# Smaller, spread-out weight casts in DRAM, and two input tiles loaded ahead of the C tiles

## The chip, the cores and the metric

The kernel runs on all 8 cores of one Trainium2 chip. Each core computes one of the 8 sequences of the batch from its own copy of the same weights; nothing passes between cores. The metric is the device time of the slowest core in microseconds. The kernel before takes 2375.83 us (median of 3 runs, 2374.01 to 2378.96).

## What is computed

One layer of a network on x of shape (8, 2048, 1024), in float32. The first half is a selective state-space block behind a layer norm, the second a gated feed-forward block with ternary weights behind another:

```
n  = layernorm(x)
xz = n @ W_in.T;  x_ssm, z = split(xz)                 # W_in 4096 x 1024
B, C = x_ssm @ W_B.T, x_ssm @ W_C.T                    # 16 states
dt = softplus(x_ssm @ W_dt.T + b_dt)                   # W_dt 2048 x 2048
h[t] = exp(dt[t] * A) * h[t-1] + dt[t] * B[t] * x_ssm[t];   y[t] = sum over states of h[t] * C[t]
x1 = x + ((y + D * x_ssm) * silu(z)) @ W_out.T * sigmoid(gate)      # W_out 1024 x 2048
q  = act_quant(layernorm(x1))
out = x1 + bitlinear(silu(bitlinear(q, w_gate)) * bitlinear(q, w_up), w_down)   # 1024 <-> 4096
```

`bitlinear` rounds the activations to 8-bit integers by row, and the weights to -1, 0, 1 by the mean of their absolute values over the whole matrix.

## The kernel before

**Tiling.** The sequence is cut into 4 chunks (`ch`) of 512 positions; the 2048 inner channels into 16 tiles (`c`) of 128. For each chunk, each tile and each of 16 states there is one scan instruction of VectorE (`scan`, line 1421) over 128 channels x 512 positions: 1024 scans in all. Around each scan ScalarE makes the decay (`a_t`, line 1062), TensorE the input term (`u_ps`, line 1630), GpSimd multiplies the states by C (`hc`, line 1023), and TensorE sums over the states (`y_ps`, line 1615). After 16 scans GpSimd gates the sum with silu(z) (`yb`, line 1038). `H_t`, `a_t` and `hc` are rings of 6 tiles, so the scans can lead GpSimd by up to 6.

**Slots.** The order of everything is written out ahead of the run as a table by slot: slot t holds scan t for 0 <= t < 1024, and slots from -80 on hold what must come before. Each engine, and SyncE (SP), which issues nearly all DMAs, goes through its own list in slot order and stops at each semaphore wait. A slot number is an order, not a time. TensorE's matmuls for later or earlier chunks are put between the scans: x and z of the next chunk, dt of the tile two ahead (needed in slot 16c - 30 or so), the feed-forward of the chunk before.

**Casts.** The weights arrive in float32 and are used in bfloat16. GpSimd issues DMAs that convert on the way (`cast`, from line 981; the list is `CASTS`, line 436): `x` is W_in's first half into SBUF (`wx0`), `first` the first two tiles of W_dt into the ring `wF`; `dt`, `z` and `o` go from DRAM to DRAM, to `wdt_s`, the second half of `win_s`, and `wout_s`. The `dt` casts take 256 rows (two tiles; 1 MB written), the `z` casts 512 rows (four tiles; 1 MB), the two `o` casts 512 rows of twice the width (2 MB). A cast waits for the landing of the cast three before it. From DRAM, SP loads single tiles into the rings `wF` (5 tiles) and `wI` (3 tiles): `w_load`, line 754, is put 24 or 20 slots ahead of the tile's use, and for chunk 0 not before the slot after its cast; it waits at line 764 (dt), 768 (o) or 791 (z) for the whole cast that holds its tile. `wx_store` writes `wx0` back to DRAM in four DMAs of 1 MB in slots -2, 5, 12 and 19.

**Start.** The input comes in tiles of 128 positions. Tiles 0 to 3 are normalized and turned ahead of slot 0 and make chunk 0. Tiles 4 to 7 (for chunk 1) use the two buffers of `xt`: tile 6 may be loaded once tile 4 is normalized (`ln1`), tile 7 once tile 5 is. In SP's list stand, in this order: x tile 4 (slot -34), x tile 5 (-32), the load of tile 2 of W_dt (-14), `bc_store` of B and C of chunk 0 (-13), the first z tile (-12), the C tiles broadcast to 128 partitions, `c_load` 0 and 1 (-11, -10), x tile 6 (-10), `c_load` 2 (-9) and 3 (-8), x tile 7 (-8), W_dt tile 3 and z tile 1 (-4), the two `firststore` (-3, -2), `wxstore` 0 (-2), `wxstore` 1 (5), z tile 2 (7), W_dt tile 4 (11), `zstore` of the first z tile and `wxstore` 2 (12), `zload` of it (14). VectorE's statistics of x tile 6 stand in slot 0 ahead of scan 0, those of tile 7 in slot 4.

**The ternary weights.** From slot 54 on the feed-forward weights are read in pieces of 128 x 1024 (`pf`, a ring of 7, line 917), 11 slots ahead of their use, one piece per 67/32 slots. A first pass (`abs`, line 1158) sums the absolute values of `w_g` and `w_u`; from slot 188 the second pass reads them again, rounds them (VectorE, line 1405), takes the sign (ScalarE, line 1171) into `p8a`, a ring of 4 tiles, and SP stores each tile (line 926) three slots later; the sign of a piece waits for the store of the piece four before it.

Of the kernel before, what the change touches and what calls it, by code (L numbers as in the profile page):

```python
# [19 lines left out]
EC, DC = E // 128, D // 128  # L20
SL = EC * N
END = NCH * SL
BEGIN, STOP = -80, END + 220
# [168 lines left out]
PARTS, _t = [], BEGIN  # L192
# [54 lines left out]
def put(engine, t, *what):  # L247
    AT[engine].setdefault(t, []).append(what)
# [16 lines left out]
for _key in FINAL:  # L265
    _t = EVICT[_key][1]
# [52 lines left out]
XT = []  # L319
for _tg in range(2):  # L320
    XT.append(("n", _tg, BEGIN, BEGIN + 2 + 2 * _tg))
XT += [("n", 4, -34, -20), ("n", 5, -32, -17), ("n", 6, -10, 0), ("n", 7, -8, 4)]
for _tg in range(8, 16):
    XT.append(("n", _tg, (_tg - 6) * N + 2, (_tg - 6) * N + 10))
for _p in range(NCH):
    _o1 = EVICT["o", _p, 0, 1][1]
    _t = EVICT["d", _p - 1, 1, 1][1] + 2 if _p else SL + 6
# [4 lines left out]
    _t = EVICT["u", _p, 7, 1][1] + 4  # L332
    if _p == 0:
        _t = max(_t, SL + 154 + 31 * 15 // 8 + 4)
    XT += [("d", 4 * _p + i, _t + i, 0) for i in range(2)]
    _t = EVICT["d", _p, 0, 1][1] + 3
# [82 lines left out]
for _p in range(NCH - 1):  # L419
    for _g in range(4):  # L420
        _t = (_p + 1) * SL + (_g + 3 if _g < 3 else 10)
# [4 lines left out]
for _k in range(NCH * EC):  # L426
    put("dve", _k * N + N + 3, "yev", _k)
    put("pool", _k * N + N + 3, "gate", _k)
    if _k < DIRECT:
# [4 lines left out]


CASTS = ([(BEGIN + i, "x", i) for i in range(8)]
         + [(BEGIN + 8, "first", 0), (BEGIN + 9, "first", 1),
            (BEGIN + 10, "dt", 1), (BEGIN + 11, "z", 0)]
         + sorted([(32 * j - 62, "dt", j) for j in range(2, 8)]
                  + [(10 * j - 6, "z", j) for j in range(1, 4)]  # L440
                  + [(SL - 44 + 16 * j, "o", j) for j in range(2)]))
CAST = {c[1:]: i for i, c in enumerate(CASTS)}
CAST_AT = {c[1:]: c[0] for c in CASTS}
for _i, _c in enumerate(CASTS):
    put("pool", _c[0], "cast", _i)
for _j in range(4):
    put("sp", -2 + 7 * _j, "wxstore", _j)


def tile_of(key, s):  # L450
# [17 lines left out]
for _t, (_key, _s) in PARTS:  # L468
    _r, _w = tile_of(_key, _s)
# [6 lines left out]
for _r, _size, _lead in (("F", RF, 24), ("I", RI, 20)):  # L476
    for _i, _w in enumerate(RING[_r]):
        _t = max(NEED[_w] - _lead, BEGIN + 20)
        if _w[0:2] == ("wdt", 0) and _w[2] < 2:
            assert _i == _w[2]  # L480
            put("sp", -3 + _i, "firststore", _i)
            continue
        if _w[1] == 0 and _w[0] in ("wdt", "wz"):
            _t = max(_t, CAST_AT[_w[0][1:], _w[2] // (2 if _w[0] == "wdt" else 4)] + 1)
        if _w[0:2] == ("wd", 0):
            _t = max(_t, PREP[-1][3] + 4)
        if _w[0:2] == ("wu", 0):
            _t = max(_t, PREP[NP0 - 1][3] + 6)
        if _i >= _size:
            _done = DONE[RING[_r][_i - _size]][0]  # L490
            _t = max(_t, _done + (3 if NEED[_w] - _done > 8 else 1))
        assert _t < NEED[_w], (_w, _t, NEED[_w])
        put("sp", _t, "wload", _r, _i)
# [27 lines left out]
def build_program():  # L521
# [6 lines left out]
    w_in = given("w_in", [32 * 128, 1024])  # L528
    w_dt = given("w_dt", [16 * 128, 2048])
    w_out = given("w_out", [8 * 128, 2048])  # L530
# [12 lines left out]
    win_s = kept("win_s", [32 * 128, 1024], BF16)  # L543
# [152 lines left out]
    def sync_program(sp):  # L696
# [56 lines left out]
        def w_load(ring, i):  # L753
            w = RING[ring][i]
            if ring == "F":
                if i >= RF:
                    sp.wait_ge(s_part, DONE[RING["F"][i - RF]][1])
                    if i - RF < 2:
                        sp.wait_ge(s_wdst, 32)
                dst = blk(wF, i % RF, 2048)  # L760
                if w[0] == "wdt":
                    ch, c = w[1:]
                    if ch == 0:
                        sp.wait_ge(s_cast[CAST["dt", c // 2]], 16)
                    src = wdt_s[c * 128:c * 128 + 128, :]
                elif w[0] == "wo":
                    p, h, d, s = w[1:]
                    if p == 0:
                        sp.wait_ge(s_cast[CAST["o", d]], 16)
                    src = wout_s[(d * 4 + s) * 128:(d * 4 + s) * 128 + 128, :]  # L770
                else:
                    m = ("wg", "wu", "wd").index(w[0])
                    j = w[3] if m < 2 else w[3] * 4 + w[4]
                    if w[1] == 0:
                        if m < 2:
                            for s in s_pst0:
                                sp.wait_ge(s, 16 * 8 * (m + 1))
                        else:
                            for s in s_pst1:
                                sp.wait_ge(s, 16 * 8)  # L780
                    dst = dst.bitcast(FP8)
                    src = wq_s[m][j * 128:j * 128 + 128, :]
                sp.dma_start(out=dst, in_=src).then_inc(s_wf[i % RF], 16)
            else:
                if i >= RI:
                    sp.wait_ge(s_part, DONE[RING["I"][i - RI]][1])
                ch, c = w[1:]
                if w[0] == "wx":
                    sp.wait_ge(s_wxst[c // 4], 16)
                elif ch < 2:  # L790
                    sp.wait_ge(s_cast[CAST["z", c // 4]], 16)
                r = (c + (EC if w[0] == "wz" else 0)) * 128
                sp.dma_start(out=blk(wI, i % RI, 1024), in_=win_s[r:r + 128, :]
                             ).then_inc(s_wi[i % RI], 16)
# [95 lines left out]
                         ).then_inc(s_outst[tg % 2], 16)  # L890

        def wx_store(j):
            for i in (2 * j, 2 * j + 1):
                sp.wait_ge(s_cast[CAST["x", i]], 16)
            sp.dma_start(out=win_s[j * 512:j * 512 + 512, :]
                         .rearrange("(c p) f -> p c f", p=128),
                         in_=wx0[:, j * 4096:j * 4096 + 4096]
                         .rearrange("p (c f) -> p c f", c=4)).then_inc(s_wxst[j], 16)

        def p_load(i):  # L900
            m, j = PREP[i][1:3]
            if i < RP:
                sp.wait_ge(s_wxst[i // 2], 16)
                sp.wait_ge(s_part, part_value(("x", 1, EC - 1)))
            elif i == NP1:
                sp.wait_ge(s_ln2, 4)
                for s in s_x1st:
                    sp.wait_ge(s, 32)
                for b, s in enumerate(s_nbst):
                    sp.wait_ge(s, nb_value(NB_TERN - 1 - (NB_TERN + 1 + b) % 2))  # L910
            before = PBEFORE[i]
            if before is not None and PREP[before][0] == "abs":
                sp.wait_ge(s_pabs, abs_value(before))
            elif before is not None:
                sp.wait_ge(s_psgn, tern_index(before) + 1)
            rows = slice(j // 4 * 128, j // 4 * 128 + 128)
            sp.dma_start(out=pbuf(i),
                         in_=w_ffn[m][rows, j % 4 * 1024:j % 4 * 1024 + 1024]
                         ).then_inc(s_pl[PBUF[i]], 16)
# [55 lines left out]
    def gpsimd_program(gp):  # L975
# [6 lines left out]
        def cast(i):  # L982
            kind, j = CASTS[i][1:]
            if i == 0:
                for s in s_xl + s_x0:
                    gp.wait_ge(s, 16)
            elif (kind, j) == ("dt", 2):
                gp.wait_ge(s_actev, ACT_ORD["wt", 0, 1])
            if i >= 3 and CASTS[i - 3][1] == "first":
                gp.wait_ge(s_first[CASTS[i - 3][2]], 16)  # L990
            elif i >= 3:
                gp.wait_ge(s_cast[i - 3], 16)
            if kind == "x":
                gp.dma_start(out=wx0[:, j * 2048:j * 2048 + 2048]
                             .rearrange("p (c f) -> p c f", c=2),
                             in_=w_in[j * 256:j * 256 + 256, :]
                             .rearrange("(c p) f -> p c f", p=128)
                             ).then_inc(s_cast[i], 16)
                return
            if kind == "first":  # L1000
                gp.dma_start(out=blk(wF, j, 2048), in_=w_dt[j * 128:j * 128 + 128, :]
                             ).then_inc(s_first[j], 16)
                return
            if kind == "z":
                r, dst, src = slice(2048 + j * 512, 2048 + j * 512 + 512), win_s, w_in
            elif kind == "dt":
                r, dst, src = slice(j * 256, j * 256 + 256), wdt_s, w_dt
            else:
                r, dst, src = slice(j * 512, j * 512 + 512), wout_s, w_out
            rows = 2 if kind == "z" else 1  # L1010
            gp.dma_start(out=dst[r, :].rearrange("(b a r) f -> a b (r f)", a=16, r=rows),
                         in_=src[r, :].rearrange("(b a r) f -> a b (r f)", a=16, r=rows)
                         ).then_inc(s_cast[i], 16)
# [678 lines left out]
```

## Time and profile before

| | |
|---|---|
| median of the runs | 2375.83 us (2374.01 to 2378.96) |
| the profiled execution | 2374.42 us, of which 2372.5 us are the span of its slowest core |
| spans of the 8 cores | 2353.2 to 2372.5 us |
| VectorE busy | 1867.4 us (79% of the span) |
| TensorE busy | 1880.2 us (79%) |
| ScalarE busy | 1541.1 us (65%) |
| GpSimd busy | 1313.9 us (55%) |
| DMA, queue of SP | 421.09 MB, 60.2% of 16 engines |
| DMA, queue of GpSimd (the casts) | 21.10 MB, 6.6% |

The profile is of the slowest core. Times are us from the start of its span. In the trace, `xt<-x` is the load of an input tile, `wdt_s<-w_dt`, `win_s<-w_in` and `wout_s<-w_out` are the dt, z and o casts (the trace writes `wx` for `wx0`), `wF<-wdt_s` the load of a W_dt tile. A line with "SPq" or "POOL ... DMA_DIRECT2D" shows the issue of a DMA, not its transfer; the landing is given apart.

### The profile page before, as it was taken

What the parts mean: (1) busy time and instruction counts of PE and PEld (TensorE: products, weight loads), DVE (VectorE), ACT (ScalarE), POOL (GpSimd) and SP (SyncE); (2) the same over time, 40 slices, a digit from 0 to 9 for tenths busy, and PEclk for the clock granted to TensorE, in tenths of its full rate; (3) what the DMA queues carried; (4) which work ended last, traced back from release to release, by engine and by line L of the source; (5) the groups of instructions that cost most, each with busy time, mean ns of one, the idle gap of its engine ahead of it and who ended that gap; (6) DMA issues with size and microseconds to landing.
All of it is one profiled execution on the core that took longest, in us unless ns stands there. A gap on an engine that the chain in (4) does not pass through costs nothing.

```text
span 2372.5 us, 34653 instructions; the slowest of 8 cores (2353.2 to 2372.5 us)
## 1 busy us (share of the span) xinstructions
PE 1880.2 (79%) x9115; PEld 901.7 (38%) x9270; DVE 1867.4 (79%) x2048; ACT 1541.1 (65%) x2545; POOL 1313.9 (55%) x1118
## 2 busy tenths in 40 slices
PE   6577677645587787778899888888886989887998
PEld 2233333212243343334344444444443444443444
DVE  2658888968787687989979999987889999895451
ACT  3559999856676897878446687885445777442550
POOL 1357767745565455456666666666665666671000
PEclk9798788766698999889999999999998999998999
DMA  9987989797787765986866535546565364655443
GB/s 161 181 175 202 260 245 255 195 199 191 257 266 235 218 215 165 223 245 190 218 217 185 170 123 154 157 119 164 190 214 137 116 164 139 173 194 174 149 136 125
DMA packets 297021, 444.42 MB, mean 187 GB/s; under 512 B 157056, under 2 KB 201472, under 8 KB 296832
## 3 DMA queue, kind: packets, MB, share of 16 engines
q1 hardware_dynamic: 290176, 421.09, 60.2%
q0 software_dynamic: 6656, 21.10, 6.6%
q8 instruction: 83, 1.36, 0.2%
q14 instruction: 106, 0.87, 0.1%
HBM read 378.68 MB, written 82.44 MB: 194 GB/s over the span
## 4 chain that ended last, share of the span: by engine, by line
PE 39%; DVE 18%; DMA 14%; ACT 11%; issue 10%; DVEq 4%; SPq 2%; POOL 1%; ACTq 0%; POOLq 0%
DVE H_t L1421 11%; PE ps L1578 9%; PE ps L1604 5%; PE u_ps L1630 4%; PE ps L1522 4%; PE ps L1505 4%; PE y_ps L1615 4%; ACT a_t L1062 3%; PE ps L1590 3%; DMA wdt_s<-w_dt 2%; PE u_ps L1578 2%; DMA wq_s<-p8a 2%; DMA sz_s<-szev 2%; DMA pf<-w_u 2%; ACT L1197 2%
## 5 line engine op out<-in xcount | busy, mean ns | idle before, releaser
L1023 POOL TENSOR_TENSOR hc<-H_t,Cb 128x512 bf16<-128x512 f32 x1024 | 1225.8, 1203 | 773.5 <-DVE H_t L1421 767.2
L1421 DVE TENSOR_TENSOR_SCAN H_t<-a_t,h_state,u_ps 128x512 f32<-128x512 f32 x1024 | 1253.1, 1264 | 111.1 <-PE u_ps L1630 79.3
L1062 ACT ACTIVATE a_t<-dtb,A_all 128x512 f32<-128x512 bf16 x1024 | 680.3, 713 | 162.2 <-DVE H_t L1421 162.0
L1630 PE MATMUL u_ps<-diag,wT 128*128 128x256 bf16 x2048 | 340.6, 294 | 261.3 <-DVE H_t L1421 260.5
L1578 PE MATMUL ps<-wF,xqF 128*128 128x512 fp8e4 x1736 | 424.7, 393 | 65.0 <-ACT gu L1130 39.2
L1630 PEld LDWEIGHTS u_ps<-diag,wT 128*128 128x128 bf16 x2048 | 199.7, 103 | 459.1 <-issue 359.2
L1615 PE MATMUL y_ps<-hc,ident 128*128 128x512 bf16 x941 | 311.3, 407 | 65.1 <-POOL hc L1023 51.0
L1578 PEld LDWEIGHTS ps<-wF,xqF 128*128 128x128 bf16 x1736 | 171.2, 100 | 266.1 <-issue 98.4
L1505 PE MATMUL ps<-xs,wF 128*128 128x512 bf16 x997 | 249.2, 393 | 3.7 <-ACT xs L1092 0.8
L1056 ACT COPY h_state<-H_t 128x2 f32<-128x2 f32 x384 | 72.1, 188 | 246.4 <-DVE H_t L1421 244.5
L1604 PE MATMUL ps<-wF,q2F 128*128 128x512 fp8e4 x768 | 182.4, 386 | 0.7 <-DMA wF<-wq_s 0.5
L1522 PE MATMUL ps<-xnF,wI 128*128 128x512 bf16 x621 | 157.3, 397 | 12.8 <-ACT szev L1124 8.6
L1615 PEld LDWEIGHTS y_ps<-hc,ident 128*128 128x128 bf16 x1024 | 95.3, 100 | 180.7 <-issue 96.3
L1505 PEld LDWEIGHTS ps<-xs,wF 128*128 128x128 bf16 x1024 | 103.3, 101 | 112.5 <-issue 18.0
L1325 DVE SCALAR_TENSOR_TENSOR gu<-ps,suam,gu 128x512 bf16<-128x512 f32 x112 | 82.8, 739 | 73.2 <-PE ps L1578 71.7
L1201 ACT ACT_TABLE_LOAD x105 | 134.7, 1283 | 1.9
L1197 ACT ACT_TABLE_LOAD x105 | 134.7, 1283 | 1.7
L1590 PE MATMUL ps<-wF,ybr 128*128 128x512 bf16 x417 | 111.8, 408 | 3.0 <-ACT xs L1092 1.7
L1604 PEld LDWEIGHTS ps<-wF,q2F 128*128 128x128 bf16 x768 | 75.9, 99 | 79.9 <-issue 5.5
L1158 ACT ACTIVATE pf<-pf 128x1024 f32<-128x1024 f32 x96 | 100.2, 1044 | 0.1
L1522 PEld LDWEIGHTS ps<-xnF,wI 128*128 128x128 bf16 x640 | 63.9, 101 | 84.0 <-issue 26.2
L1072 ACT ACTIVATE spt<-ps,bcap 128x512 f32<-128x512 f32 x64 | 43.5, 679 | 80.3 <-PE ps L1505 78.7
(145 smaller groups left out, 1710.0 us busy)
## 6 DMA issues: line engine op xcount, KB each, us to landing
wF<-wq_s SPq DMA_DIRECT2D x192, 512.0 KB, 4.1
pf<-w_g SPq DMA_DIRECT2D x64, 512.0 KB, 7.8
pf<-w_u SPq DMA_DIRECT2D x64, 512.0 KB, 7.9
wF<-wout_s SPq DMA_DIRECT2D x64, 512.0 KB, 5.1
wF<-wdt_s SPq DMA_DIRECT2D x62, 512.0 KB, 5.8
wI<-win_s SPq DMA_DIRECT2D x81, 256.0 KB, 5.4
pf<-w_d SPq DMA_DIRECT2D x32, 512.0 KB, 5.4
xt<-x SPq DMA_DIRECT2D x28, 512.0 KB, 5.9
```

The lines of the kernel that those rows point to most:

```text
L1023: gp.tensor_tensor(blk(hc, t % RC), blk(H_t, t % RH), blk(Cb, t % N), ALU.mult).then_inc(s_hc, 1)
L1062: sc.activation(blk(a_t, tau % RA), blk(dtb, k % 3), ACTF.Exp, scale=A_all[:, tau % SL:tau % SL + 1]).then_inc(s_exp, 1)
L1197: sc.preload_act_table_set("silu_and_others")
L1201: sc.preload_act_table_set("natural_log_exp_and_others")
L1421: ve.tensor_tensor_scan(blk(H_t, tau % RH), blk(a_t, tau % RA), u_tile(tau), h_state[:, at:at + 1], ALU.mult, ALU.add).then_inc(s_scan, 1)
L1505: m = te.matmul(b0[:, :], blk(wt, k, 128), blk(xs, ch % 2 * EC + k), start=(k == 0), stop=(k == EC - 1))
L1522: m = te.matmul(b0[:, :], blk(wt, k, 128), blk(src, k), start=(k == 0), stop=(k == DC - 1))
L1578: m = te.matmul(b0[:, :], xqF[:, at:at + 128], blk(wt, k), start=(k == 0), stop=(k == DC - 1))
L1590: m = te.matmul(ps[BANK[key][j]][:, :], ybr[:, at:at + 128], blk(wt, k), start=(s == 0 and k == 0), stop=(s == 3 and k == 3))
L1604: m = te.matmul(ps[BANK[key][j]][:, :], q2[:, at:at + 128], blk(wt, s % 2 * 4 + k), start=(s == 0 and k == 0), stop=(s == 7 and k == 3))
L1615: m = te.matmul(y_ps[:, :], ident[:, :], blk(hc, tau % RC), start=(tau % N == 0), stop=(tau % N == N - 1))
L1630: m = te.matmul(u_ps[:, at:at + 256], blk(wT[k % 3], b, 128), diag[:, dg:dg + 256], start=True, stop=True)
```

## The change

It edits the tables and the five functions that follow them.

- `dt` casts: 14 of 128 rows (tiles 2 to 15) in slots 16c - 56, in place of 7 of 256 rows in slots -70 and 32j - 62. The wait of a cast on ScalarE's copy of the second `wT` stays on the one that begins with tile 4.
- `z` casts: 16 of 128 rows, the first in slot -70, the others in slots 16c - 30, in place of 4 of 512 rows in slots -69, 4, 14 and 24.
- `o` casts: 8 of 128 rows in slots 144, 156, ..., 228, in place of 2 of 512 rows in slots 212 and 228.
- Each cast has its own semaphore, and a load waits for the cast of its own tile. The slots of the `w_load`s follow their uses as before; all are later than their casts.
- `wx_store`: 8 DMAs of 512 KB in slots 0, 4, ..., 28; two share a semaphore, and who waits for it waits for both.
- x tiles 6 and 7: loads in slots -16 and -14 (from -10 and -8), so ahead of the load of W_dt tile 2, `bc_store` and the C tiles; their statistics in slots 2 and 6 (from 0 and 4).

The number of casts goes from 23 to 48; the bytes and the rows of a packet stay.

```diff
-XT += [("n", 4, -34, -20), ("n", 5, -32, -17), ("n", 6, -10, 0), ("n", 7, -8, 4)]
+XT += [("n", 4, -34, -20), ("n", 5, -32, -17), ("n", 6, -16, 2), ("n", 7, -14, 6)]
...
 CASTS = ([(BEGIN + i, "x", i) for i in range(8)]
-         + [(BEGIN + 8, "first", 0), (BEGIN + 9, "first", 1),
-            (BEGIN + 10, "dt", 1), (BEGIN + 11, "z", 0)]
-         + sorted([(32 * j - 62, "dt", j) for j in range(2, 8)]
-                  + [(10 * j - 6, "z", j) for j in range(1, 4)]
-                  + [(SL - 44 + 16 * j, "o", j) for j in range(2)]))
+         + [(BEGIN + 8, "first", 0), (BEGIN + 9, "first", 1), (BEGIN + 10, "z", 0)]
+         + sorted([(16 * c - 56, "dt", c) for c in range(2, EC)]
+                  + [(16 * c - 30, "z", c) for c in range(1, EC)]
+                  + [(144 + 12 * j, "o", j) for j in range(8)]))
...
-for _j in range(4):
-    put("sp", -2 + 7 * _j, "wxstore", _j)
+for _j in range(8):
+    put("sp", 4 * _j, "wxstore", _j)
...
-            _t = max(_t, CAST_AT[_w[0][1:], _w[2] // (2 if _w[0] == "wdt" else 4)] + 1)
+            _t = max(_t, CAST_AT[_w[0][1:], _w[2]] + 1)
...
-                        sp.wait_ge(s_cast[CAST["dt", c // 2]], 16)
+                        sp.wait_ge(s_cast[CAST["dt", c]], 16)
...
-                        sp.wait_ge(s_cast[CAST["o", d]], 16)
+                        sp.wait_ge(s_cast[CAST["o", 4 * d + s]], 16)
...
-                    sp.wait_ge(s_wxst[c // 4], 16)
+                    sp.wait_ge(s_wxst[c // 4], 32)
                 elif ch < 2:
-                    sp.wait_ge(s_cast[CAST["z", c // 4]], 16)
+                    sp.wait_ge(s_cast[CAST["z", c]], 16)
...
         def wx_store(j):
-            for i in (2 * j, 2 * j + 1):
-                sp.wait_ge(s_cast[CAST["x", i]], 16)
-            sp.dma_start(out=win_s[j * 512:j * 512 + 512, :]
+            sp.wait_ge(s_cast[CAST["x", j]], 16)
+            sp.dma_start(out=win_s[j * 256:j * 256 + 256, :]
                          .rearrange("(c p) f -> p c f", p=128),
-                         in_=wx0[:, j * 4096:j * 4096 + 4096]
-                         .rearrange("p (c f) -> p c f", c=4)).then_inc(s_wxst[j], 16)
+                         in_=wx0[:, j * 2048:j * 2048 + 2048]
+                         .rearrange("p (c f) -> p c f", c=2)).then_inc(s_wxst[j // 2], 16)
...
-            elif (kind, j) == ("dt", 2):
+            elif (kind, j) == ("dt", 4):
...
-                r, dst, src = slice(2048 + j * 512, 2048 + j * 512 + 512), win_s, w_in
+                r, dst, src = slice(2048 + j * 128, 2048 + j * 128 + 128), win_s, w_in
             elif kind == "dt":
-                r, dst, src = slice(j * 256, j * 256 + 256), wdt_s, w_dt
+                r, dst, src = slice(j * 128, j * 128 + 128), wdt_s, w_dt
             else:
-                r, dst, src = slice(j * 512, j * 512 + 512), wout_s, w_out
+                r, dst, src = slice(j * 128, j * 128 + 128), wout_s, w_out
```

## Rows read from the trace of the kernel before

**Rows 1.** Chain of waits, to 130 us: start, length, what.

```profile
48.26 15.40 DMA wdt_s<-w_dt
64.14 10.29 DMA bc_s<-BCsb
75.38 10.51 DMA xt<-x
91.51 22.39 DMA wdt_s<-w_dt
114.37 21.00 DMA sz_s<-szev
```

**Rows 2.** SP in order of time: start, length, line, DMA issued.

```profile
74.49 0.80 SPq L821 DMA_DIRECT2D Cb<-bc_s  x2
```

**Rows 3.** VectorE in order of time, waits in brackets.

```profile
61.81 0.81 DVE L1252 TENSOR_SCALAR nb<-xt,lnc 128x1024 bf16<-128x1024 f32 x1 [3.06 <-ACT lnc L1152]
...
73.22 1.43 DVE L1390 TENSOR_TENSOR diag<-mask,BT 128x256 int32<-128x256 int32 x4 [0.19 <-issue]
85.98 0.69 DVE L1235 BATCH_NORM_STATS2 st<-xt 128x6 f32<-128x512 f32 x1 [11.33 <-DMA xt<-x]
```

**Rows 4.** GpSimd in order of time, waits in brackets.

```profile
51.18 0.57 POOL L1011 DMA_DIRECT2D win_s<-w_in  x1 [2.33 <-DMA wF<-w_dt]
89.24 2.33 POOL L1023 TENSOR_TENSOR hc<-H_t,Cb 128x512 bf16<-128x512 f32 x2 [37.49 <-DVE H_t L1421]
...
94.71 0.61 POOL L1011 DMA_DIRECT2D win_s<-w_in  x1
...
111.53 0.60 POOL L1011 DMA_DIRECT2D win_s<-w_in  x1
...
138.24 1.15 POOL L1038 TENSOR_TENSOR yb<-ysum,szb 128x512 bf16<-128x512 f32 x1 [16.64 <-DMA szb<-sz_s]
...
437.08 1.16 POOL L1038 TENSOR_TENSOR yb<-ysum,szb 128x512 bf16<-128x512 f32 x1
...
465.99 1.61 POOL L1038 TENSOR_TENSOR yb<-ysum,szb 128x512 bf16<-128x512 f32 x1
...
501.01 1.15 POOL L1038 TENSOR_TENSOR yb<-ysum,szb 128x512 bf16<-128x512 f32 x1
...
547.15 1.33 POOL L1038 TENSOR_TENSOR yb<-ysum,szb 128x512 bf16<-128x512 f32 x1
```

**Rows 5.** DMA issues by kind, 465 to 500 us: count, KB each, us to landing.

```profile
pf<-w_g SPq DMA_DIRECT2D x6, 512.0 KB, 22.8
wout_s<-w_out POOLq DMA_DIRECT2D x1, 2048.0 KB, 25.6
wq_s<-p8a SPq DMA_DIRECT2D x6, 128.0 KB, 22.4
```

**Rows 6.** The same, 410 to 440 us.

```profile
wq_s<-p8a SPq DMA_DIRECT2D x4, 128.0 KB, 4.8
```

**Rows 7.** Waits of ScalarE, 460 to 535 us: total, times, longest.

```profile
ACT p8a L1171 <- DMA wq_s<-p8a: 27.3, 6, 9.5
```

**Rows 8.** DMA queues and issues, 330 to 380 us: packets, MB, share of 16 engines.

```profile
q1 hardware_dynamic: 6044, 11.30, 78.0%
q0 software_dynamic: 272, 1.05, 13.6%
...
pf<-w_u SPq DMA_DIRECT2D x14, 512.0 KB, 8.7
```

**Rows 9.** DMA issues to 700 us.

```profile
wdt_s<-w_dt POOLq DMA_DIRECT2D x7, 1024.0 KB, 17.3
```

**Rows 10.** Line 1011, 158.3 to 158.5 us: one dt cast.

```profile
DMA to landing us min/median/max: 11.3/11.3/11.3
```

**Rows 11.** Waits of SP, 130 to 430 us.

```profile
SPq L764 <- DMA wdt_s<-w_dt: 40.9, 5, 10.9
```

**Rows 12.** Busy time by stretch: PE, PEld, DVE, ACT, POOL, PEclk, DMA share, GB/s.

```profile
350.00:400.00 50.00, 37.17 (x170) 16.89 (x173) 44.73 (x43) 49.51 (x98) 39.90 (x37) 0.82 0.95 253
```

More of the change, by code:

```diff
@@ L902, in p_load @@
             if i < RP:
-                sp.wait_ge(s_wxst[i // 2], 16)
+                sp.wait_ge(s_wxst[i // 2], 32)
                 sp.wait_ge(s_part, part_value(("x", 1, EC - 1)))
```

## The prediction

> **What bounds the kernel now.** I read the 40 slices on the page of the profile first: VectorE has two holes at the start and sits at 7 tenths near 500 us, while from 1000 us on it is at 9 tenths, and the DMA engines are at 8 or 9 tenths for the first 600 us. All that the change touches lies in chunk 0, so I asked there for the chain of waits, then for each engine in order of time, then for landing times by stretch. Three places lose time, and in each a cast is in the way.
>
> First, the start. Scan 0 is ready at about 75 us, when VectorE's last work ahead of it ends, but VectorE then waits 11.3 us for x tile 6, until 85.98 [rows 3]. That tile was issued at 75.4 [rows 1], as it stands in SP's list behind C tiles that SP issues at 74.5 [rows 2]; and those wait for `bc_store`, 32 KB that take 10.3 us [rows 1] because the first z cast (1 MB, issued at 51 [rows 4], behind a dt cast of 1 MB that began at 48.3 [rows 1]) fills the DMA engines until about 74. GpSimd's first `hc` comes at 89.24 [rows 4].
>
> Second, 91 to 138 us. The cast of W_dt tiles 4 and 5 is issued at 91.5 and takes 22.4 us [rows 1]. SP waits for it from its slot 11 on, and behind that wait stands the store of the first z tile: issued at 114.4, it takes 21.0 us for 128 KB [rows 1], since a z cast issued at 94.7, another at 111.5 [rows 4] and 1 MB stores of `wx0` are under way. ScalarE has both `szev` buffers full and GpSimd waits 16.6 us for that tile, until 138.24 [rows 4].
>
> Third, 467 to 530 us. The o casts (2 MB each) take 25.6 us for the first [rows 5]. While it runs, a 128 KB store of `p8a` takes 22.4 us and a piece of `pf` 22.8 [rows 5]; without a cast the store takes 4.8 [rows 6]. A ring of 4 gives a store 8.4 - 3 = 5.4 slots before ScalarE wants its tile back. ScalarE therefore waits 27.3 us for six such stores [rows 7]. The gates of GpSimd, one per 16 slots, show what it costs the scans: 28.9 us from 437.08 to 465.99, then 35.0, then 46.1 to 547.15 [rows 4], so 6.1 + 17.2 = 23.3 us too much.
>
> Between them, from about 200 to 430 us, ScalarE is the bound: 49.5 us busy of 50 [rows 12]. A slot takes (437.08 - 138.24) / 176 = 1.70 us there, by gates 0 and 11 [rows 4].
>
> **The change, part by part.** The sum is against the profiled execution's 2374.4 us (2372.5 us of span); the median of the runs shown is 1.4 us above it, and I add that at the end.
>
> *x tiles 6 and 7 earlier, smaller casts ahead of slot 0.* Tile 7 waits for `ln1` of tile 5, which ends at 62.6 [rows 3], tile 6 for that of tile 4, some 5 us before. So they are issued then, about 18 and 15 us earlier, and both land by about 73. They pass W_dt tile 2, `bc_store` and four C loads. `bc_store` was issued at 64.1 [rows 2] and can't go before ScalarE has made its tile, about then, so it loses nothing, and VectorE no longer waits: scan 0 can start at 75. What is late next is the first C tile. Ahead of slot 0 the casts now write z 0.25 + dt 0.5 + z 0.25 + dt 0.5 = 1.5 MB instead of 2. At the rate of the long cast, 25.6 / 2 = 12.8 us per MB [rows 5], they end at 48.3 + 19 = 67.5, some us later beside the x tiles. I take `bc_store` landed at 70, the C tile at 79 (9 us), and the first `hc` at 79 instead of 89.24: -10. Bounds: -14 (VectorE's own readiness, 75) and -4 (`bc_store` and the C tile take the 10.3 us again and 11 more).
>
> *dt and z casts from slot 0 on.* Before slot 25 they write 1.5 MB (z 2 and 3, dt 4 and 5) instead of 3, and the `wx0` stores ahead of the first `zstore` are three of 512 KB instead of two of 1 MB. But the cast of W_dt tile 4 moves from slot 2 to slot 8, three slots ahead of SP's wait. GpSimd issued the cast of slot 14 at 111.5 [rows 4]; six `hc` of 2.33 / 2 us before, at 104.5, is slot 8; with the 10 us, and VectorE not held by x tile 7 either, at 92. The nearest row for 512 KB is half of 17.3 [rows 9], the far one half of the 22.4 of this very cast [rows 1]; I take 12. So the `zstore` goes at 104 instead of 114.4, takes some 7 us instead of 21, and with the load of 4 us GpSimd has its tile at 116. It gets to that gate at 121.6 - 12 = 109 or so. The wait shrinks from 16.6 to about 7, and the 2 us that I gave for VectorE come on top: -11. Bounds: -17 (the wait gone) and 0 (the small cast brings the same 21 us). A z tile is no new wait there: z tile 2 is cast in slot 2 and loaded in slot 7.
>
> *SP's waits in the middle.* Fourteen dt loads now stand 2 to 4 slots behind their cast (16c - 54 against 16c - 56), and z loads of even tiles 2 to 5. A dt cast of 1 MB takes 11.3 us alone [rows 10] and 17.3 in traffic [rows 9]; half of it 6 to 9. Less 3.4 us of lead SP waits 5 us or so at each, at about 16 places from slot 26 to 188: 80 us in all, against the five of 8.2 us that it had there [rows 11], and each shorter than those. Queued behind it are the `pf` loads, whose lead of 11 slots is 18.7 us against 8.7 of landing [rows 8], the z and y stores and their loads, with about 5 slots. Waits of up to 10.9 us [rows 11] cost ScalarE nothing before, as it was 99% busy. I cost it at 0. If that cover were gone, see the rivals.
>
> *More traffic in slots 144 to 188.* Four o casts and three z casts come into the stretch in which the DMA engines are busiest. By 330 to 380 us the casts' queue takes 13.6% of 50 us for 1.05 MB, 6.5 us per MB, and SP's queue 78.0% [rows 8]. In 44 slots (74 us) the change adds 2 + 0.75 MB, 18 us: 0.78 + 0.12 + 0.24 = 1.14 of what there is. Backlog that way is 10 us; the `pf` lead has 18.7 - 8.7 = 10 us to give. I take +5 (bounds 0 and +15).
>
> *The o casts in the tern pass.* Four of 512 KB in slots 192 to 228 replace two of 2 MB. A store now meets at most some 9 us of cast, so 9 + 4.8 = 13.8 us against 5.4 slots, 9.2 us: up to 4.7 us of wait, at four places, if it falls right behind the cast; half, 9 us, is my value, and it takes in the wait of SP for z tile 14 (cast in slot 194, right behind o tile 4; load in 196), behind which `p8a` stores queue. Of 23.3 us, 14 go: -14. Bounds: -23 and 0.
>
> *The rest.* 25 more casts cost GpSimd 25 x 0.6 us of issue (0.57 to 0.61 for 1 MB, [rows 4]): 15 us over 300, in its gaps; it waits for scans between nearly all groups of `hc`. Four more `wxstore` cost SP 2 us where it is waiting anyway. Both 0 (up to +3).
>
> A rule of the Trainium skill speaks against small casts. By "DMA: Bandwidth & Descriptors", section "Anatomy of one DMA — SWDGE (gpsimd) path", each DMA of this queue has a fixed cost of about 2.0 us; 25 more would be 50 us of it, mostly the wait for the last write's receipt. By the trace 2 MB took 25.6 us and 1 MB 11.3 [rows 5, 10], which leaves no such fixed part beside the data when they are taken as a line, and casts may overlap by three; so by the trace the sum stays, and by the rule SP's waits would grow by up to 2 us each.
>
> Sum: -10 - 11 + 0 + 5 - 14 = -30. 2374.4 - 30 = 2344.4, and with the 1.4 us 2346. After slot 256 every list is as before, so the gain should stand to the end.
>
> **The rivals.** (A) The DMA engines are the bound of the middle. Before, the bytes of the z and o casts were moved in stalls, so to speak for free. The 1.14 above speaks for it; against it that ScalarE waited for no `pf` load there. Then the middle costs the full +15, and the o part gives only 9: -10 - 11 + 15 - 9 = -15, 2361.
>
> (B) The casts were never the price. A store in traffic takes 20 us whatever the size of the casts, as the stores of `wx0` and the `pf` pieces fill the queue; only the x tile's wait goes: -10 + 5 = -5, 2371. For it speaks that at 114 us both kinds were under way; against it the 4.8 us of [rows 6] beside 22.4, with the same `pf` loads.
>
> (C) Slower: SP's waits. Place: dt and z loads right behind their casts, slots 26 to 188. Price: the `pf` loads, z stores and y stores queue behind each. It decides from the point at which a small cast takes over 3.4 + 10 = 13 us, for then wait and landing exceed the 18.7 us of `pf`'s lead. At 17.3 us, as the casts of 1 MB took, each of 12 dt and z places in the `abs` pass would lose 4 us, 48 in all, against the gains of 10 + 11 + 14: +13, 2389. Against it speaks 11.3 us for twice the bytes [rows 10].
>
> (D) All of it: start -14, second stall -17, o casts -20, middle 0: -51, 2325.
>
> **How the numbers follow.** The forecast (2336 to 2356) has 0.50, A and what lies between it and the forecast 0.20, B 0.09, C 0.08, D 0.13. The predicted time is 2346. The range leaves out C and the ends of B and D: 2328 to 2369. A difference of 0.2%, 5 us, is about what a measurement of this kernel can tell from no change. B lies on that edge and gives half to "same"; slower is C alone: faster 0.87, same 0.05, slower 0.08.
>
> **What would show it.** Right: x tile 6 issued before 60 us, no wait of VectorE for it, the first `hc` near 79; the gate's wait for `szb` under 8 us and the gate before 122; the z stores at 5 to 9 us; small casts landing in 6 to 10; ScalarE's wait for `wq_s<-p8a` under 12 us over slots 200 to 240; gates 12 to 14 at about 31 us each. Wrong: waits of ScalarE for `pf` between 200 and 430 us (A), z stores still at 20 us (B), waits of SP at line 764 over 10 us each with ScalarE under 95% busy (C). The forecast is wrong as a whole if chunk 0 ends earlier by its 30 us and the later chunks give it back.

## The result and the profile after

The changed kernel takes 2365.35 us (median of 29 runs) beside 2375.11 for the kernel before, 0.9957 of it, 95% interval 0.9946 to 0.9969: 10 us faster (7 to 13). The forecast was 2346 us, 29 to 30 us faster. In some executions one die runs at a lower clock; the ratios leave them out, and of the profile of e5 below only cores 0 to 3, the other die, are read.

The profiled execution has spans of 2339.5 to 2359.8 us (2348.5 in the mean of the 8 cores; before: 2353.2 to 2372.5, mean 2360.9). The slowest core is now core 5. Lines of `kernel.py` are 1 or 2 lower than before from the functions on.

To see where time went I use the gates of GpSimd, one `yb` instruction per 16 slots, as in [rows 4]. Of the kernel after, GpSimd in order of time (waits in brackets):

```profile
79.77 2.69 POOL L1021 TENSOR_TENSOR hc<-H_t,Cb 128x512 bf16<-128x512 f32 x2 [22.89 <-DMA Cb<-bc_s]
...
111.78 1.16 POOL L1036 TENSOR_TENSOR yb<-ysum,szb 128x512 bf16<-128x512 f32 x1
...
170.87 1.16 POOL L1036 TENSOR_TENSOR yb<-ysum,szb 128x512 bf16<-128x512 f32 x1
...
206.75 1.16 POOL L1036 TENSOR_TENSOR yb<-ysum,szb 128x512 bf16<-128x512 f32 x1
...
380.15 1.16 POOL L1036 TENSOR_TENSOR yb<-ysum,szb 128x512 bf16<-128x512 f32 x1
...
410.65 1.16 POOL L1036 TENSOR_TENSOR yb<-ysum,szb 128x512 bf16<-128x512 f32 x1 [6.16 <-DMA szb<-sz_s]
```

Gate 0 is 26 us earlier than in [rows 4] and waits for nothing; from gate 2 to gate 3 stand 35.9 us, and gate 10 waits for a DMA, which it did not before. The same lines of all 8 cores, as means, give the ledger of the change (length from gate to gate; gate k stands in slot 16k + 19):

| | before | after | difference |
|---|---|---|---|
| first `hc` | 86.0 | 77.5 | -8.5 |
| gate 0 (at) | 134.7 | 110.2 | -24.5 |
| gates 1, 2 | 56.0 | 59.1 | +3.1 |
| gate 3 | 27.6 | 33.8 | +6.2 |
| gates 4, 5, 7 | 83.6 | 84.1 | +0.5 |
| gates 6, 8 | 52.0 | 56.2 | +4.2 |
| gates 9, 10 | 48.9 | 61.6 | +12.7 |
| gates 11, 12 | 60.4 | 64.3 | +3.9 |
| gates 13, 14 | 80.0 | 61.1 | -18.9 |
| gates 15 to 19 | 184.3 | 182.5 | -1.8 |
| gate 19 (at) | 727.5 | 712.9 | -14.6 |

The start gains 24.5 us and the tern pass (the second pass over the ternary weights) 18.9, but between them 30.6 are lost: at gate 12 the changed kernel stands 6 us behind. What it is ahead by at gate 19 it mostly keeps: 13.7 us at the last gate, 63. The spans end 12.4 us apart, the runs 10; with spans 20 us apart from core to core I read nothing into the rest.

ScalarE tells where the middle goes. Waits of ScalarE in the kernel after, 170 to 210 us and then 350 to 410 us (total, times, longest):

```profile
ACT szev L1122 <- DMA sz_s<-szev: 8.5, 2, 6.8
...
ACT pf L1156 <- DMA pf<-w_u: 6.9, 4, 4.4
ACT szev L1122 <- DMA sz_s<-szev: 6.6, 1, 6.6
```

Before, ScalarE of the slowest core waited for no DMA in these stretches, and from 350 to 400 us it was 49.5 us busy of 50 [rows 12]. Now it waits for a z store at gate 3, and for pieces of `pf` and a z store at gates 9 and 10. The DMA queues of the kernel after, 330 to 380 us (packets, MB, share of 16 engines; issues with KB and us to landing):

```profile
q1 hardware_dynamic: 4290, 8.85, 65.9%
q0 software_dynamic: 645, 2.32, 29.8%
...
pf<-w_u SPq DMA_DIRECT2D x13, 512.0 KB, 17.9
...
wout_s<-w_out POOLq DMA_DIRECT2D x2, 512.0 KB, 12.4
...
xt<-x SPq DMA_DIRECT2D x1, 512.0 KB, 21.0
...
sz_s<-szev SPq DMA_DIRECT2D x4, 128.0 KB, 15.3
```

Against [rows 8] the casts' share has gone from 13.6 to 29.8% and that of SP's queue down from 78.0 to 65.9: it moves 8.85 MB where it moved 11.30, and a piece of `pf` lands after 17.9 us instead of 8.7. The lead of such a piece, 11 slots, is 18.7 us. And SP, 130 to 430 us (waits: total, times, longest), against [rows 11]:

```profile
SPq L763 <- DMA wdt_s<-w_dt: 54.0, 8, 9.3
SPq L807 <- DMA sz_s<-szev: 49.6, 5, 15.1
SPq L790 <- DMA win_s<-w_in: 35.6, 5, 10.4
```

So there were two theories for the 27.5 us that gates 3 to 12 lose. **Traffic**: the casts ask for more than the DMA engines have left where they now stand. **Queue**: SP stands at a load whose cast has just been issued, and z stores and `pf` loads behind it in its list are late.

### The profile page after: what moved, and what is told of

It is laid out like the page before. It is cut to its first block, busy times and chain, and to the rows that moved or that the text cites. A ratio compares the mean times of both kernels' runs of the same rounds, so it can differ in the third digit from the quotient of the medians.

```text
span 2359.8 us, 34862 instructions; the slowest of 8 cores (2339.5 to 2359.8 us)
## 1 busy us (share of the span) xinstructions
PE 1899.1 (80%) x9270; PEld 903.0 (38%) x9270; DVE 1880.8 (80%) x2048; ACT 1544.7 (65%) x2545; POOL 1324.8 (56%) x1143
## 3 DMA queue, kind: packets, MB, share of 16 engines
q1 hardware_dynamic: 290240, 421.09, 60.4%
## 4 chain that ended last, share of the span: by engine, by line
PE 42%; DVE 20%; issue 10%; ACT 10%; DMA 10%; DVEq 5%; SPq 3%; POOL 1%; ACTq 0%; POOLq 0%
DVE H_t L1419 12%; PE ps L1576 10%; PE ps L1602 6%; PE ps L1520 5%; PE u_ps L1628 5%; PE ps L1503 4%; PE y_ps L1613 4%; ACT a_t L1060 3%; PE ps L1588 3%; DMA sz_s<-szev 3%; PE u_ps L1576 2%; DMA pf<-w_u 2%; ACT L1195 2%; DMA wq_s<-p8a 1%; DVE diag L1388 1%
## 5 line engine op out<-in xcount | busy, mean ns | idle before, releaser
L1576 PE MATMUL ps<-wF,xqF 128*128 128x512 fp8e4 x1736 | 429.9, 396 | 66.0 <-ACT gu L1128 39.2
L1613 PE MATMUL y_ps<-hc,ident 128*128 128x512 bf16 x1024 | 333.0, 409 | 68.4 <-POOL hc L1021 63.4
L1199 ACT ACT_TABLE_LOAD x105 | 134.7, 1283 | 1.9
L1195 ACT ACT_TABLE_LOAD x105 | 134.7, 1283 | 1.7
L1520 PEld LDWEIGHTS ps<-xnF,wI 128*128 128x128 bf16 x640 | 64.3, 102 | 87.6 <-issue 31.3
```

The lines of the kernel that those rows point to most:

```text
L1195: sc.preload_act_table_set("silu_and_others")
L1199: sc.preload_act_table_set("natural_log_exp_and_others")
L1520: m = te.matmul(b0[:, :], blk(wt, k, 128), blk(src, k), start=(k == 0), stop=(k == DC - 1))
L1576: m = te.matmul(b0[:, :], xqF[:, at:at + 128], blk(wt, k), start=(k == 0), stop=(k == DC - 1))
L1613: m = te.matmul(y_ps[:, :], ident[:, :], blk(hc, tau % RC), start=(tau % N == 0), stop=(tau % N == N - 1))
```

## Experiments

Times are given as ratios to the kernel before in the same jobs; "us" behind one is the ratio times 2375.8. Gate lengths are means over the 8 cores of one profile.

**The o casts later (e1).**

```diff
-                  + [(144 + 12 * j, "o", j) for j in range(8)]))
+                  + [(192 + 8 * j, "o", j) for j in range(8)]))
```

> The changed kernel with the eight o casts in slots 192 + 8j (192 to 248) instead of 144 + 12j. In the changed kernel gates 8, 9 and 10 (slots 131 to 179) take 2.2, 3.6 and 9.1 us more than before, and ScalarE waits 5 to 10 us for pf pieces there. Traffic theory (the o casts fill the DMA engines in slots 144 to 190): ScalarE's waits for pf fall to 0 and gates 9 and 10 go back to some 26.5 and 23 us; the tern pass, gates 11 to 14, takes the whole of the o casts and loses 5 to 10 us of its 19; time about 5 to 8 us below the changed kernel, 2357 to 2361. Queue theory (SP stands behind small dt and z casts and behind z stores, whatever the o casts do): gates 9 and 10 keep at least 9 of their 12.7 us, and the time stays within 3 us of the changed kernel or rises.

0.9928 (0.9902 to 0.9954), 2359 us. Gates 9 and 10 take 26.1 and 23.8 us, 49.9 against 48.9 before and 61.6 after; ScalarE's wait for `pf` in 350 to 455 us falls from 8.2 to 0.1 us, though that for `p8a` stores is 8.6 us (means of the cores; after: 4.5). Gate 12 is back to 28.7. The tern pass has to pay instead, and not as I thought: gate 13 takes 39.6 us and gate 15, which was 41, 47.0, while gate 14 is at 28.5. VectorE waits there (core 5, 455 to 580 us), mostly for the input term at gate 13 and for pieces of `pf` at gate 15:

```profile
DVE pf L1403 <- DMA pf<-w_g: 8.5, 3, 4.7
DVE H_t L1419 <- PE u_ps L1628: 7.9, 1, 7.9
...
DVE pf L1403 <- DMA pf<-w_u: 2.8, 1, 2.8
```

This run also goes some way to tell size from place. Its o casts are small, and all eight stand in the tern pass, as the two large ones did, though from slot 192 on and not 212. Gates 13 to 15 take 115.1 us: 122.7 before, 102.0 after. So small casts with all their bytes in the tern pass gain 8 of the 21 us.

Traffic, as far as gates 9 to 12 go: they lose 0.6 us against before, where the changed kernel lost 16.6. Gates 3, 6 and 8 are untouched (33.9, 28.1, 27.9), so they have another cause.

**The dt and z casts 8 slots earlier (e2).**

```diff
-         + sorted([(16 * c - 56, "dt", c) for c in range(2, EC)]
-                  + [(16 * c - 30, "z", c) for c in range(1, EC)]
+         + sorted([(16 * c - 64, "dt", c) for c in range(2, EC)]
+                  + [(16 * c - 38, "z", c) for c in range(1, EC)]
```

> The changed kernel with every dt and z cast after the first z 8 slots earlier (dt 16c - 64, z 16c - 38), so that SP's loads stand 10 slots behind their casts instead of 2; sizes, o casts and everything else as in the changed kernel. Queue theory (SP is held at the load of a tile whose cast was just issued, and the z stores behind it are late): SP's waits for wdt_s and win_s casts in 130 to 430 us fall from about 100 us to under 10, ScalarE's wait for szev buffers (8 to 18 us by core) to under 4, and the kernel is 8 to 12 us faster than the changed one: 2353 to 2357. Traffic theory: the waits of SP go, but the z stores still land in 7 to 20 us and ScalarE still waits for them; time within 3 us of the changed kernel (2362 to 2368).

0.9907 (0.9890 to 0.9924), 2354 us, the best so far and within what the queue theory gave. Of SP's waits, 130 to 430 us, these are left:

```profile
SPq L807 <- DMA sz_s<-szev: 39.7, 5, 12.6
...
SPq L763 <- DMA wdt_s<-w_dt: 4.0, 1, 4.0
```

Gates 6 and 8 are at 26.1 and 25.7, as before: here the queue theory holds, with 4 us. Gate 12 takes 31.1 instead of 32.6 and gate 13 28.9 instead of 30.8. But gate 3 stays at 32.9 with ScalarE's wait of 6.9 us for z stores, which the queue theory had wanted gone, and gates 9 and 10 take 27.6 and 33.1, 60.7 in sum, with ScalarE still waiting 10.4 us for `pf` (mean of the cores, 350 to 455 us). So each theory holds in a place of its own, traffic at gates 9 and 10 and queue at gates 6 and 8; gate 3 is explained by neither run. The first `hc` comes at 82.4 here, 4.9 us later than in the changed kernel, and gate 0 at 110.7 all the same.

**The o casts as before (e3).** The changed kernel with two o casts of 512 rows in slots 212 and 228.

> The changed kernel with the o casts as in the kernel before: two of 2 MB in slots 212 and 228. Traffic theory: gates 8 to 12 lose only 0 to 4 us against before instead of 18.8, and gates 13 and 14 are again 33 and 46 us, so the two effects cancel (18.9 against about 16) and the time is 2362 to 2369, as the changed kernel. If the small dt and z casts are what costs in the middle, gates 8 to 12 stay some 10 us or more longer than before and the time is 2372 to 2380, no better than before.

0.9971 (0.9952 to 0.9989), 2369 us. Gates 8 to 12 lose 2.6 us against before; gates 13 and 14 take 34.1 and 43.5 us, and ScalarE waits there, 455 to 550 us, as in [rows 7]:

```profile
ACT p8a L1169 <- DMA wq_s<-p8a: 24.4, 5, 11.0
```

In the changed kernel that wait is 6.2 us. The two large o casts in the tern pass make it. That it is their size more than their place e1 shows for this wait: with all eight small casts in the tern pass it is 6.3 us in the same stretch and 13.9 from 350 to 580 us, where the kernel before has 26.8 (means of the cores).

**x tiles 6 and 7 alone (e4).** The kernel before with their loads in slots -16 and -14.

> The kernel before with only x tiles 6 and 7 in slots -16 and -14 (statistics in 2 and 6). The changed kernel has its first hc 8.5 us and gate 0 24.5 us earlier than before (means of the cores). If the x tile's place is what starts the scans earlier, the first hc comes 5 to 8 us earlier here too, near 79 us (the 1 MB z cast still delays the C tiles some), and gate 0 by the same 5 to 8, as the 22 us cast of tiles 4 and 5 and the 21 us z store stay: time 2367 to 2371. If the smaller casts are what starts them earlier, the first hc comes under 3 us earlier and the time is that of the kernel before.

0.9991 (0.9976 to 1.0006): not told from no change, and below both of the sizes that I had written down for the x tile. The first `hc` comes 4.2 us earlier, gate 0 only 2.0. GpSimd in order of time:

```profile
82.86 2.71 POOL L1023 TENSOR_TENSOR hc<-H_t,Cb 128x512 bf16<-128x512 f32 x2 [31.82 <-DMA Cb<-bc_s]
...
133.84 1.15 POOL L1038 TENSOR_TENSOR yb<-ysum,szb 128x512 bf16<-128x512 f32 x1 [23.43 <-DMA szb<-sz_s]
```

With x tile 6 there, the C tile is what the first `hc` waits for, and what it gains is waited away at gate 0 (23.4 us instead of 16.6), as the z store behind the 1 MB cast still lands when it did.

**The four o casts of the abs pass moved to where the engines are free (e5).**

```diff
-                  + [(144 + 12 * j, "o", j) for j in range(8)]))
+                  + [(18 + 8 * j if j < 4 else 148 + 12 * j, "o", j) for j in range(8)]))
```

> The kernel of e2 (dt and z casts 8 slots earlier) with the first four o casts in slots 18, 26, 34, 42 and the other four in 196, 208, 220, 232, none in 144 to 190. Traffic theory (an o cast costs what the DMA engines have not to spare where it stands; in the kernel before they were 67% busy from 140 to 200 us): gates 9 and 10 go from 27.6 and 33.1 us back to 26 and 23, gates 1 to 4 keep their length within 3 us in sum, ScalarE's waits for pf in 350 to 455 us go from 10 to 0, and the time falls by 8 to 12 us from e2: 2342 to 2347. Rival (an o cast costs some 2 us wherever it stands, as a fixed part per cast or through its writes): the loss moves to gates 1 to 4, 6 us or more there, and the time stays within 4 us of e2.

0.9908 (0.9874 to 0.9942), 2354 us and not the 2342 to 2347 expected; the interval is too wide to tell it from e2. The trace does, by cores 0 to 3 of both: gates 9 and 10 at 26.6 and 22.6 us (e2: 27.0 and 33.4), gates 13 and 14 at 28.5 and 29.1, gates 1 to 4 at 120.8 in sum (e2: 120.0), and ScalarE waits for no `pf` in 350 to 455 us. Gate 14 comes 12.7 us earlier than in e2. The spans are 2317.0 to 2331.1, in e2 2330.8 to 2344.5.

**No cast in slots 40 to 62 (e6).** In e2's kernel the cast of W_dt tile 7 to slot 36, z tile 5 to 38, z tile 6 to 64.

> The kernel of e2 with the casts of W_dt tile 7 and z tile 5 in slots 36 and 38 and of z tile 6 in 64, so that none stands in slots 40 to 62, where SP issues the first burst of pf pieces. Gate 3 takes 32.9 us in e2 and 33.8 in the changed kernel, 27.6 before, with a wait of ScalarE for a szev buffer of 5 to 6 us. If the casts in that stretch delay the z stores, the wait goes and gate 3 takes 28 to 29 us: 2350 to 2353. If the burst itself (7 pieces of 512 KB) is what the z stores stand behind, gate 3 stays over 31 us and the time within 2 us of e2 (2352 to 2357).

0.9894 (0.9876 to 0.9912), 2351 us. Gate 3 takes 27.5 us (27.6 before), and ScalarE's wait for z stores in 160 to 210 us is this:

```profile
ACT szev L1122 <- DMA sz_s<-szev: 0.5, 1, 0.5
```

In slots 48 to 55 SP issues seven pieces of `pf`, 3.5 MB at once. Before, no cast stood in slots 40 to 62; the change puts three there (40, 50 and 56). Casts beside that burst are the 6.2 us of gate 3; the burst alone, as before and here, costs nothing. Gate 6, where two of the moved casts now stand close together, takes 27.5 us (e2: 26.1).

**The stores of wx0 whole (e7).**

> The changed kernel with the stores of wx0 as before: four of 1 MB in slots -2, 5, 12 and 19. Cast theory: the start was gained by the smaller casts; gate 0 stays within 3 us of 110.2 and the time within 4 of the changed kernel. Store theory: the first z store stood behind 2 MB of wx0 stores and not behind casts; gate 0 goes back by 8 us or more (118 to 128), and the time by as much.

0.9962 (0.9944 to 0.9979), the changed kernel's time; the first `hc` at 77.9, gate 0 at 111.5 (110.2). Halving these stores gives at most 1 us here.

**Small z casts in the old slots (e8).**

> The changed kernel with its sixteen z casts of 128 rows at the slots of the four old ones: tiles 1 to 3 in -69 to -67, 4 to 7 in slot 4, 8 to 11 in 14, 12 to 15 in 24. Sizes as in the changed kernel, bytes by slot as before. Size theory (a small cast lets others through): first hc 77 to 80 and gate 0 110 to 116 as in the changed kernel. Volume theory (what counts is the 1.5 MB of z weights that moved behind slot 34): gate 0 goes back to 120 to 134, and the first hc by some 4 us, to 81. In the middle both expect gates 6 and 8 to be as before (26 us), as SP's z loads no longer stand right behind their casts; that is 3 to 6 us given back.

0.9970 (0.9954 to 0.9986). The first `hc` comes at 81.0, gate 0 at 125.3: 60% of the way back. But GpSimd was held as well, by the rule that a cast waits for the one three before it. Its waits, 85 to 130 us:

```profile
POOL win_s L1009 <- DMA win_s<-w_in: 15.4, 2, 11.4
```

So small pieces in the old amount don't give the start, but whether the DMA engines or GpSimd at its own casts lose it, this run leaves open. Two more things came out. Gates 6 and 8 stay at 28.2 and 28.1 with no wait of SP for a z cast, against what I had written. And gates 9 and 10 take 26.6 and 24.3 us with all eight o casts in their new slots: without the z casts beside them the o casts cost 2 us there.

**The dt casts alone 8 slots earlier (e10).**

> The changed kernel with only its dt casts 8 slots earlier (16c - 64); z casts as in the changed kernel. In the changed kernel gates 6 and 8 take 28.2 and 28.0 us (before: 26.2, 25.8), with z casts all done early still 28.2 and 28.1, with both 8 slots earlier 26.1 and 25.7. If it is SP's wait at the dt loads that costs these 2 us each, both go to 26; if either wait is enough (z or dt), both stay above 27.5. SP's waits for wdt_s in 140 to 350 us fall from 47 to under 5, those for win_s stay near 24. Time: 3 to 6 us below the changed kernel if dt, within 2 if not.

0.9953 (0.9936 to 0.9970): no gain over the changed kernel. Gates 6 and 8 take 27.2 and 27.0, half of the way, so neither alternative as written. Of the SP waits, 140 to 350 us, that for z casts grows from 24.0 to 33.5 us (means of the cores), where I had it unchanged, and no other cast wait is left:

```profile
SPq L790 <- DMA win_s<-w_in: 38.9, 4, 12.3
```

SP waits at whichever load still has its cast in flight. Gates 9 and 10 take 27.5 and 34.3, as long in sum as after.

**The small o casts alone (e11).** The kernel before with only its o casts as changed.

> The kernel before with only the o casts as changed: eight of 128 rows in slots 144 + 12j. Its z casts are all done by slot 30, its dt casts in 144 to 188 are two of 1 MB. Traffic theory (in the changed kernel it was the sum of z, dt and o casts that filled the DMA engines in slots 144 to 190): gates 8 to 12 lose 0 to 5 us, not 18.8, gates 13 and 14 take 28.5 and 30 instead of 33.4 and 46.6, sum -13 to -21: 2355 to 2363. Rival (small o casts by themselves cost the abs pass its time): gates 9 and 10 lose 10 us or more and the time is 2366 to 2372.

0.9956 (0.9932 to 0.9979), 2365 us: as much as the whole change. Gate 9 is untouched (26.3), gates 10 to 12 lose 5.5 + 1.9 + 1.4, gates 13 and 14 take 28.5 and 29.8, a gain of 21.7. The 8.8 us lost at gates 10 to 12 lie between what the two theories gave (0 to 5 us, 10 or more), so this run decides for neither alone: one o cast in 12 slots is more than the abs pass can hide even without z casts beside it. At gates 9 and 10 it loses 5.4 us and e8 2.0; the two kernels differ there in the size of the dt casts, which no run isolates.

**All of it moved (e9).** e6 with the o casts in slots 18, 24, 30, 36 and 196, 208, 220, 232.

> The kernel of e6 (dt and z casts 8 slots earlier, none in slots 40 to 62) with the first four o casts in slots 18, 24, 30, 36 and the others in 196, 208, 220, 232. Traffic theory, effects add: gate 3 at 27 to 29 us, gates 9 and 10 at 26 and 23, gates 13 and 14 at 28 to 30; 10 to 14 us below e6 at gate 14, 30 to 36 below the kernel before at the end: ratio 0.985 to 0.988, 2337 to 2343. Rival (the 2 MB of o casts in 18 to 42 push dt and z casts and the first pf burst back): gate 3 or gates 1 and 2 take 5 us or more of it again, ratio over 0.988.

0.9871 (0.9843 to 0.9898), 2345 us, 31 us faster than before (24 to 37) and 20 faster than the changed kernel. The ratio is where I expected it, the time just above the 2337 to 2343 that I gave beside it, and the interval reaches over the rival's 0.988. Spans are 2312.6 to 2330.0. Gate 3 takes 28.8 us, gates 9 and 10 26.2 and 22.5, gates 13 and 14 28.5 and 29.0. The DMA queues at 330 to 380 us, core 0:

```profile
q1 hardware_dynamic: 5234, 11.43, 76.1%
q0 software_dynamic: 448, 1.57, 18.1%
...
pf<-w_u SPq DMA_DIRECT2D x14, 512.0 KB, 7.3
```

`pf` lands after 7.3 us again, and at 350 to 410 us ScalarE is busy 57.2 us of 60 (after: 45.6):

```profile
350.00:410.00 60.00, 41.45 (x180) 18.08 (x182) 49.59 (x49) 57.21 (x109) 46.19 (x43) 0.76 0.84 232
```

The effects nearly add: at gate 14, e9 stands 16.7 us ahead of e2, where e6 alone gave 7.3 and e5 12.7 (cores 0 to 3). At the last gate it is 38.9 us ahead of the kernel before. That the time comes to what I had forecast for the change itself is chance: the casts stand elsewhere, and the terms are others.

## Why the prediction was wrong

The gains came, and somewhat larger than forecast (3.5 us at gate 0, 4.9 in the tern pass). The step that failed is what the middle costs: the traffic in slots 144 to 188, put at +5, measured 16.6 us; SP's waits, put at 0, some 7.6 (1.5 of it, at gate 12, stands in both); and 6.2 us at gate 3 stood in no term. Without the luck of the larger gains the forecast would have missed by more.

**The start: right in sum, a little too small.** Forecast -21 at gate 0, measured -24.5; the first `hc` at 77.5 (79), the first z store issued at 101.6 on core 5 (104), landed after 4.3 us (7), no wait at the gate (7). VectorE no longer waits for x tile 6, and scan 0 begins at 73.2 (75):

```profile
73.22 2.45 DVE L1419 TENSOR_TENSOR_SCAN H_t<-a_t,h_state,u_ps 128x512 f32<-128x512 f32 x2 [0.26 <-issue]
```

The split into -10 and -11 is not shown. The x tiles alone gave 2.0 us at gate 0 (e4), and in e2 a first `hc` 4.9 us later moved gate 0 by 0.5. No run has the small casts without the x tiles, and e8 leaves open whether their size or their later bytes count.

And 3.1 us of the gain are given back at gates 1 and 2, which I had not counted. TensorE is nearly always busy there. Two stretches of the kernel after and of before, from gate 0 to gate 2 each (PE, PEld, DVE, ACT, POOL, PEclk, DMA share, GB/s):

```profile
112.00:170.00 58.00, 55.83 (x296) 28.02 (x295) 44.92 (x42) 45.23 (x84) 39.87 (x38) 1.00 0.51 129
```

```profile
138.00:194.00 56.00, 54.65 (x287) 27.78 (x292) 42.80 (x40) 41.98 (x81) 40.03 (x37) 0.99 0.66 148
```

TensorE is 96 and 98% busy. The runs that keep the stall at gate 0, e4 and e11, take 56.3 and 56.1 us for gates 1 and 2; e1, e2, e3, e6 and e7, without it, 58.5 to 59.1. That the stall let TensorE get ahead is my reading; no run isolates it.

**The o casts in the tern pass: right.** Forecast -14 of 23.3, measured -18.9. e3 and e11 show it from both sides: 16.5 us go and 21.7 come with size and place of the o casts together. By e1 small casts with all the bytes left in the tern pass are worth 8 us (gates 13 to 15); the rest came with half of the bytes taken out of it, which the abs pass then had to carry.

**More traffic in slots 144 to 188: the mechanism right, the term mis-sized.** I had +5 with +15 as the end; gates 9 to 12 lost 16.6, and 0.6 with the o casts taken out (e1). I had worked out a demand of 1.14 and let a lead of 10 us swallow 10 us of backlog. Two things speak against that. The lead protects `pf` alone: z stores, their loads, `p8a` and the x tiles stand in the same queue with a lead of some 5 slots, and where a piece of `pf` takes 17.9 us, a z store takes 15.3. And the lead was to be used up twice, for SP's own waits come out of it too; but that added little, as with those for casts down to 4.0 us (e2) gates 9 and 10 still take 60.7 of their 61.6 us. With 17.9 of the 18.7 us of lead gone on landing alone, ScalarE waited for `pf` with or without them. Rival A, 2361 us with 0.20, was this mechanism at its full price, and nearly the measured time.

**SP's waits in the middle: not 0.** The waits themselves were as forecast (54.0 + 35.6 = 90 us where I had 80). My cover was that waits of up to 10.9 us had cost ScalarE nothing. There had been five of them in 300 us; now there are thirteen, some two within 16 slots. Gates 6 and 8 lost 4.2 us by them (e2), gates 12 and 13 some 3.4. It is the same mechanism as rival C, at about a sixth of its price of 48.

**A step that was missing: gate 3, +6.2.** I had compared the amounts of traffic by pass and not looked where in SP's list 3.5 MB of `pf` go out at once. The change puts three casts beside them, and e6 takes them out again.

**The rule on the fixed cost of a DMA.** The Trainium skill, "DMA: Bandwidth & Descriptors", section "Anatomy of one DMA — SWDGE (gpsimd) path", has about 2.0 us for each, and I had let the long casts speak against it. That was a choice of rows: 2 MB in 25.6 us and 1 MB in the 11.3 of a quiet stretch leave no fixed part, but with the 17.3 us of [rows 9] the same line leaves 9.0. Issues of casts in the kernel after, 45 to 560 us (count, KB written, us to landing):

```profile
wdt_s<-w_dt POOLq DMA_DIRECT2D x14, 512.0 KB, 9.8
win_s<-w_in POOLq DMA_DIRECT2D x16, 256.0 KB, 8.6
wout_s<-w_out POOLq DMA_DIRECT2D x8, 512.0 KB, 12.5
```

Half the bytes save 1.2 us of 9.8; as a line that leaves 7.4 us that don't shrink, more than the rule's 2.0. The 9.8 beside the 17.3 us of 1 MB leave 2.3. So the trace agrees that there is such a part; its size stays open, as the casts compared stand in different slots and traffic. It didn't decide: e9 has the same 48 casts, and none of its gates 3 to 14 is over 1.5 us longer than before. But small casts that land after 9.8 and 8.6 us, and not 6 to 9, go with SP's waits of 54.0 / 8 = 6.8 and 35.6 / 5 = 7.1 us where I had 5.

## What to carry to other kernels

A long DMA can cost those in flight beside it more in time than in bandwidth: cutting it into pieces is worth what the shortest lead in that stretch can't bear. Here two transfers of 2 MB, cut into eight, gave 8 us where they stood and up to 22 us there once half of the pieces stood elsewhere. So where the pieces go matters as much as their size: sum the demand by stretch with everything that shares the queue, look for bursts in the list of the issuing engine, and put the pieces where the engines are free, 10 slots and not 2 ahead of the load that waits for them. Count a lead once, for landing, wait of the queue and backlog together. That last rule is an argument; here the landing alone used the lead up.

## What I had not expected of the hardware

Under a cast of 2 MB a store of 128 KB took 22.4 us and under none 4.8 [rows 5, 6]; but under a steady train of 256 and 512 KB casts other transfers get slower too: the four stores of z took 15.3 us in the median and an x tile 21.0 in 330 to 380 us of the kernel after. SP's queue then had 65.9% of the engines' time and moved 8.85 MB in 50 us, where it moves 11.3 to 11.4 with the casts' queue below 19% [rows 8]. The same 21.1 MB of casts, spread otherwise, let it.
